# A decoder layer with feed-forward weights prepared in another order, and its causal attention restaged by one step

## The edit

The feed-forward chunks are loaded and split in an order of their own (LOAD_ORDER, HI_ORDER), between the last chunks of the second output projection; the ring has 11 buffers, and F.7 stands in the buffer of the keys. ScalarE's high parts of the second attention lie in earlier slots; GpSimd's order follows. In both attentions the first step of tile 1's output projection is put ahead of the last steps of tile 0. In the causal attention the exponentials lie one slot earlier, ahead of the high part of the next query tile, and maxima, values and most output steps one slot later. In the cross attention's scores the negated maxima are added by four matmuls of 512 columns ahead of the products, where eight of 256 came after them. The 24 matmuls named "before y", whose result is unused, go.

```diff
--- before.py
+++ after.py
@@ -45,9 +45,15 @@
                + [f"F.{i}" for i in range(O_CHUNKS)])
 CHUNK = {name: c for c, name in enumerate(CHUNK_NAMES)}
 CHUNKS = len(CHUNK_NAMES)
-RING = 10
-
-F_PLACE = {0: "C0", 1: "C1", 2: "H0", 3: "H1"}
+
+
+LOAD_ORDER = (CHUNK_NAMES[:CHUNK["O1.6"]] + ["F.0", "F.1", "O1.6", "O1.7", "F.4", "F.5", "F.6", "F.2", "F.3", "F.7"])
+HI_ORDER = (CHUNK_NAMES[:CHUNK["O1.6"]] + ["F.0", "O1.6", "F.1", "O1.7", "F.4", "F.5", "F.6", "F.2", "F.3", "F.7"])
+F_ORDER = [int(name[2:]) for name in HI_ORDER if name[0] == "F"]
+assert sorted(LOAD_ORDER) == sorted(HI_ORDER) == sorted(CHUNK_NAMES)
+RING = 11
+
+F_PLACE = {0: "C0", 1: "C1", 2: "H0", 3: "H1", 7: "K0"}
 PLACES = [f"R{i}" for i in range(RING)] + list(F_PLACE.values())
 PLACE, _ring = [], 0
 for _name in CHUNK_NAMES:
@@ -60,11 +66,11 @@
 LOADS = [len(b) + 1 for b in BEFORE]
 
 HI_FIRST = 6
-HI_AT = [dict(zip((3, 11, 13, 19), range(HI_FIRST, RING)))
-         | dict(zip((27, 29, 35, 37, 43, 45, 51, 53, 59, 61, 67, 75), range(RING, CHUNK["V1.0"]))),
-         dict(zip((3, 5, 11), range(CHUNK["Q1.2"], CHUNK["Q1.5"])))
-         | dict(zip((19, 21, 27, 29, 35, 37, 43, 45, 51, 53, 59), range(CHUNK["Q1.5"], CHUNK["F.0"])))
-         | dict(zip((67, 69, 75, 77, 83, 85), range(CHUNK["F.0"], CHUNK["F.6"])))]
+HI_SLOTS = [(3, 11, 13, 19, 27, 29, 35, 37, 43, 45, 51, 53, 59, 61, 67, 75),
+            (3, 5, 11, 13, 19, 21, 23, 27, 29, 35, 37, 43, 45, 51, 53, 59, 61, 67, 69, 75, 77)]
+HI_AT = [dict(zip(HI_SLOTS[0], HI_ORDER[HI_FIRST:CHUNK["V1.0"]])),
+         dict(zip(HI_SLOTS[1], HI_ORDER[CHUNK["Q1.2"]:CHUNKS - 1]))]
+assert [len(a) for a in HI_AT] == [len(a) for a in HI_SLOTS]
 
 CTX_AFTER = CHUNK["O0.3"]
 CONST_AFTER = CHUNK["O0.5"]
@@ -108,9 +114,12 @@
 
 
 OUT_AT = {64: [(0, 0)], 65: [(1, 0)], 66: [(2, 0)], 69: [(0, 1), (1, 1)], 72: [(2, 1), (3, 0)], 73: [(3, 1), (4, 0)],
-          78: [(4, 1), (5, 0)], 82: [(5, 1)], 83: [(6, 0), (6, 1)], 84: [(7, 0), (7, 1)]}
-TIMES = [Offsets(high=9, low=10, maxes=12, turn=15, scores=23, exps=26, pv=29, den=1, refine=5, high2=6, low2=7,
-                 out=OUT_AT),
+          78: [(4, 1), (5, 0)], 82: [(5, 1)], 83: [(0, 0), (0, 1)],
+          84: [(6, 0), (6, 1)], 85: [(7, 0), (7, 1)]}
+SECOND_TILE_AT = (84, 83)
+OUT_AT_CAUSAL = {sl + (sl >= 69 and sl not in (72, 73)): steps for sl, steps in OUT_AT.items()}
+TIMES = [Offsets(high=9, low=10, maxes=13, turn=15, scores=23, exps=25, pv=30, den=1, refine=5, high2=6, low2=7,
+                 out=OUT_AT_CAUSAL),
          Offsets(high=8, low=9, maxes=12, turn=15, scores=23, exps=25, pv=29, den=1, refine=4, high2=5, low2=6,
                  out=OUT_AT)]
 VALUE_STEPS = [{(7, 0): range(0, 4), (11, 0): range(4, 8), (15, 0): range(8, 10), (16, 1): range(10, 12),
@@ -126,7 +135,7 @@
 H0_AT, H1_AT = 5, 2
 SECOND_HALF_AT = [0, 2]
 
-WARM_UP = {"before x": 62, "x": 36, "before y": 24, "y": 16}
+WARM_UP = {"before x": 62, "x": 36, "before y": 0, "y": 16}
 
 
 def slot_task(sl, offset, length=1, step=1):
@@ -168,6 +177,7 @@
             c_raw.append(before_rounding(f"c_raw_{n}", [P, 2, D]))
             ct.append(sb(f"ct_{n}", [P, KT, T], FP32R))
         on = [sb(f"on_{n}", [P, UNITS, T], FP32R) for n in ("hi", "lo")]
+        k_raw = before_rounding("k_raw", [P, 2, D])
         keys = sb("keys", [P, NKV, 2, T], FP32R)
         v_sb = sb("v_sb", [P, TT, KV], FP32)
         part = [sb(f"part{i}", [P, 2, T], FP32R) for i in range(PARTS)]
@@ -217,12 +227,17 @@
             where, i = PLACE[c][0], int(PLACE[c][1:])
             if where == "R":
                 return whi[i][:, :], wlo[i][:, :]
-            t = (ct if where == "C" else ht)[i][:, :, :].rearrange("p k t -> p (k t)")
+            if where == "K":
+                t = keys[:, 0:4, :, :].rearrange("p u w t -> p (u w t)")
+            else:
+                t = (ct if where == "C" else ht)[i][:, :, :].rearrange("p k t -> p (k t)")
             return t[:, 0:D], t[:, D:2 * D]
 
         def raw_place(c):
 
             where, i = PLACE[c][0], int(PLACE[c][1:])
+            if where == "K":
+                return k_raw[:, 1, :]
             return wraw[i][:, :] if where == "R" else (c_raw if where == "C" else h_raw)[i][:, 1, :]
 
         heads = stack.enter_context(nc.psum_tensor("heads", [P, G, HALF], FP32))
@@ -335,7 +350,7 @@
 
             hi, raw = place(c)[0], raw_place(c)
             if CHUNK_NAMES[c][0] == "F":
-                engine.wait_ge(f_scaled, int(CHUNK_NAMES[c][2:]) + 1)
+                engine.wait_ge(f_scaled, F_ORDER.index(int(CHUNK_NAMES[c][2:])) + 1)
             else:
                 engine.wait_ge(raw_in[PLACE[c]], 16 * LOADS[c])
             copy(hi, raw).then_inc(hi_split[PLACE[c]], 1)
@@ -354,7 +369,7 @@
 
             def load_up_to(c):
                 while loaded[0] <= min(c, CHUNKS - 1):
-                    n = loaded[0]
+                    n = CHUNK[LOAD_ORDER[loaded[0]]]
                     held = CHUNK_NAMES[BEFORE[n][-1]] if BEFORE[n] else "-"
                     if held[0] in "QK" or (held[0] == "V" and held[3:] == "1"):
 
@@ -371,6 +386,9 @@
                     elif PLACE[n][0] == "H":
 
                         wait_full(sp, f"Q1.{UNITS - 1}")
+                    elif PLACE[n][0] == "K":
+
+                        sp.wait_ge(score_full, 2 * UNITS)
                     sp.dma_start(raw_place(n), chunks[n]).then_inc(raw_in[PLACE[n]], 16)
                     loaded[0] += 1
 
@@ -462,19 +480,16 @@
             for tt in range(TT):
                 added = nc.gpsimd.tensor_tensor(xres[:, tt, :], xres[:, tt, :], bo_sb[:, :], ALU.add)
             added.then_inc(bias_added, 1)
-            for c in range(CHUNK["Q1.2"], CHUNK["F.0"]):
+            for c in range(CHUNK["Q1.2"], CHUNK["O1.5"]):
                 split(c)
-
-            scale_f(0)
-            for i in range(O_CHUNKS - 2):
-                if i < O_CHUNKS - 3:
-                    scale_f(i + 1)
-                split(CHUNK[f"F.{i}"])
-            for i in range(O_CHUNKS - 2, O_CHUNKS):
-                scale_f(i)
-            split(CHUNK[f"F.{O_CHUNKS - 2}"])
+            for scaled, name in ((0, "O1.5"), (None, "F.0"), (1, "O1.6"), (None, "F.1"), (4, "O1.7"), (None, "F.4"),
+                                 (5, None), (6, "F.5"), (2, "F.6"), (3, "F.2"), (None, "F.3"), (7, "F.7")):
+
+                if scaled is not None:
+                    scale_f(scaled)
+                if name is not None:
+                    split(CHUNK[name])
             quantise_end(0)
-            split(CHUNK[f"F.{O_CHUNKS - 1}"])
             quantise_end(1)
 
         @block.scalar
@@ -541,7 +556,7 @@
                         act.wait_ge(norm_done, unit_of(attn, u) + 1)
                         nc.scalar.activation(on[0][:, u, :], obank[u % 2], ACT.Copy).then_inc(on_hi, 1)
                     if sl in HI_AT[attn]:
-                        split_hi(act, scalar_copy, HI_AT[attn][sl])
+                        split_hi(act, scalar_copy, CHUNK[HI_AT[attn][sl]])
 
             for row, src in ((0, bq2), (D // P, bk2)):
                 rows = src.rearrange("(c p) -> c p", p=P)
@@ -574,9 +589,8 @@
                 transposed_high("h", 1, half, ht)
             split_hi(act, scalar_copy, CHUNK["V1.1"])
             timeline(1)
+            split_hi(act, scalar_copy, CHUNK["F.7"])
             rsqrt_guess(NORM["y"])
-            split_hi(act, scalar_copy, CHUNK["F.6"])
-            split_hi(act, scalar_copy, CHUNK["F.7"])
             transposed_high("y", 0, 0, on)
             rsqrt_guess(NORM["y"] + 1)
             transposed_high("y", 0, 1, on)
@@ -973,16 +987,22 @@
                     for g in range(G):
                         nc.tensor.matmul(by_block_of_heads[:, g, 1, P:S], identb[:, :], mask_kq[:, :],
                                          start=True, stop=False)
+                else:
+                    for g in range(G):
+                        rows = slice(HD * g, HD * (g + 1))
+                        nc.tensor.matmul(by_block_of_heads[:, g, :, :], ones_r[rows, :],
+                                         mneg[n % 2][rows, :].unsqueeze(1).to_broadcast([HD, 2, S]),
+                                         start=True, stop=False, tile_position=(HD * g, 0))
                 for kt in (1, 0):
                     q0 = kt * P if causal else 0
-                    for i, (a, b) in enumerate(PRODUCTS + ((None, None),)):
+                    for i, (a, b) in enumerate(PRODUCTS + (((None, None),) if causal else ())):
                         for g in range(G):
                             rows = slice(HD * g, HD * (g + 1))
                             left = ones_r[rows, :] if a is None else keys[rows, u, b, kt * P:(kt + 1) * P]
                             right = mneg[n % 2][rows, q0:S] if a is None else q[rows, a, q0:S]
                             last = nc.tensor.matmul(by_block_of_heads[:, g, kt, q0:S], left, right,
-                                                    start=i == 0 and not (causal and kt),
```

(7 more changed lines are left out.)

## The computation

```python
# B=8, S=256, D=1024; 32 query heads, 8 key/value heads of 32
x = x + attn(layernorm(x), Wq, Wk, Wv, Wo)                      # rotary embedding, causal
x = x + xattn(layernorm(x), ctx, ctx, Wq, bq, Wk, bk, Wv, bv, Wo, bo)   # no mask
x = x + ffn(layernorm(x), weight, weight_scale)

def ffn(x, weight, weight_scale):
    xb = x.reshape(-1, K // 128, 128)
    s = max(abs(xb), axis=-1) / 448.0
    a = (xb / s).astype(float8_e4m3fn).astype(float32) * s     # a scale for each row and block of 128
    w_deq = weight * weight_scale                              # a scale for each block of 128 x 128
    return a @ w_deq.T
```

## Baseline

| | before |
|---|---|
| time, median of 3 runs | 266.14 us |
| the profiled execution's own time | 265.44 us |
| its span on the slowest core (core 2) | 263.7 us |
| spans of the 8 cores | 260.1 to 263.7 us |
| mean granted clock of core 2, of the others | 0.985, 0.993 to 1.000 |
| TensorE busy (matmuls) | 239.9 us, 91% |
| VectorE, ScalarE, GpSimd busy | 151.9, 113.8, 152.0 us |
| chain that ended last, by engine | TensorE 62%, VectorE 17%, ScalarE 10%, GpSimd 3% |

### One profiled run, no edit

The page is one execution under the profiler, slowest core; times in us unless marked ns, Lnnn a source line. Parts: engine busy times, 40 slices in busy tenths (PEclk is TensorE's granted clock), DMA queues, the critical chain, the costliest instruction groups (busy, mean ns, idle before and its releaser), DMA issues.

```text
span 263.7 us, 6235 instructions; the slowest of 8 cores (260.1 to 263.7 us)
## 1 busy us (share of the span) xinstructions
PE 239.9 (91%) x2651; PEld 198.5 (75%) x2651; DVE 151.9 (58%) x291; ACT 113.8 (43%) x180; POOL 152.0 (58%) x81
## 2 busy tenths in 40 slices
PE   2779999999999999899999999999999989699995
PEld 2769998778777767488998878877767468478783
DVE  2665755557666760562655455666663269998322
ACT  1372522645475436304376257666574732110000
POOL 4289573427697633005469955677679985581500
PEclk9999999999999999999999999999999999959999
DMA  6999322853112200029940642215071005000022
GB/s 135 334 332 295 144 71 91 262 183 143 36 48 82 80 4 2 0 79 272 307 144 0 241 159 82 82 25 217 2 263 62 0 2 159 0 0 2 0 80 80
DMA packets 9119, 29.66 MB, mean 113 GB/s; under 512 B 1146, under 2 KB 1540, under 8 KB 9092
## 3 DMA queue, kind: packets, MB, share of 16 engines
q1 hardware_dynamic: 8496, 28.22, 33.4%
q10 hardware_dynamic: 596, 1.05, 1.1%
HBM read 28.22 MB, written 1.05 MB: 111 GB/s over the span
## 4 chain that ended last, share of the span: by engine, by line
PE 62%; DVE 17%; ACT 10%; issue 4%; POOL 3%; DMA 3%; SPq 0%; ACTq 0%; DVEq 0%
PE acc L829 10%; PE acc L998 9%; PE acc L831 8%; PE acc L830 8%; PE heads L945 6%; ACT probs_a L525 4%; PE heads L983 4%; ACT probs_b L525 3%; PE heads L831 3%; PE heads L829 3%; PE heads L830 3%; DMA xres<-in_x 3%; DVE mx L756 2%; PE acc L959 2%; POOL w_raw L433 1%
## 5 line engine op out<-in xcount | busy, mean ns | idle before, releaser
L347 POOL TENSOR_TENSOR w_lo<-w_raw,w_hi 128x1024 fp32r<-128x1024 f32 x44 | 105.7, 2421 | 78.2 <-ACT w_hi L485 78.2
L485 ACT ACTIVATE w_hi<-w_raw 128x1024 fp32r<-128x1024 f32 x44 | 44.9, 1056 | 9.6 <-POOL w_raw L433 5.8
L756 DVE TENSOR_REDUCE mx<-heads 128x4 f32<-128x1024 f32 (+1 forms) x32 | 33.5, 1088 | 22.7 <-PE heads L950 13.2
L829 PE MATMUL acc<-ht_hi,w_hi 128*128 128x256 f32 x144 | 43.3, 301 | 0.0
L830 PE MATMUL acc<-ht_hi,w_lo 128*128 128x256 f32 x144 | 40.6, 282 | 0.0
L831 PE MATMUL acc<-ht_lo,w_hi 128*128 128x256 f32 x144 | 40.6, 282 | 0.0
L829 PEld LDWEIGHTS acc<-ht_hi,w_hi 128*128 128x128 f32 x144 | 27.3, 190 | 4.5 <-issue 3.3
L830 PEld LDWEIGHTS acc<-ht_hi,w_lo 128*128 128x128 f32 x144 | 27.4, 190 | 0.2
L831 PEld LDWEIGHTS acc<-ht_lo,w_hi 128*128 128x128 f32 x144 | 27.4, 190 | 0.0
L829 PE MATMUL acc<-w_hi,on_hi 128*128 128x512 f32 x44 | 18.7, 425 | 3.0 <-DVE on_lo L775 3.0
L525 ACT ACTIVATE probs_a<-heads 128x1024 f32<-128x1024 f32 (+1 forms) x16 | 13.8, 917 | 10.1 <-PE heads L983 6.7
(11 more groups left out here) (195 smaller groups left out, 506.2 us busy)
## 6 DMA issues: line engine op xcount, KB each, us to landing
w_raw<-in_chunks SPq DMA_DIRECT2D x44, 512.0 KB, 5.7
xres<-in_x SPq DMA_DIRECT2D x4, 256.0 KB, 5.8
c_raw_lo<-in_ctx SPq DMA_DIRECT2D x2, 512.0 KB, 7.4
out_x<-xres ACTq DMA_DIRECT2D x4, 256.0 KB, 2.0
bo_sb<-in_bo SPq DMA_DIRECT2D x1, 512.0 KB, 5.5
c_raw_hi<-in_chunks SPq DMA_DIRECT2D x1, 512.0 KB, 5.9
c_raw_lo<-in_chunks SPq DMA_DIRECT2D x1, 512.0 KB, 8.0
h_raw_hi<-in_chunks SPq DMA_DIRECT2D x1, 512.0 KB, 5.4
```

Of the source, the lines that this page charges most:

```text
L347: tensor_tensor(lo, raw_place(c), hi.bitcast(FP32), ALU.subtract).then_inc(lo_split[PLACE[c]], 1)
L485: return nc.scalar.activation(dst, src, ACT.Copy)
L756: nc.vector.reduce_max(mx[n % 2][:, qt, :].rearrange("p (g d) -> p g d", d=HD)[:, :, 0], by_block_of_heads[:, :, qt, 0:nk], AX.X).then_inc ...
L829: high = nc.tensor.matmul(dst, left[0], right[0], start=first, stop=False)
```

## A guess before measuring

TensorE, busy for 91% of the span, was taken as the bound, with gains only where it waits: 266.1 - 5.0 (turn to the feed-forward) - 3.0 (causal attention) + 1.5 (ScalarE) = 259.6 us, range 255.5 to 264.5 us.

## Measured

The edit saved 3.4% of the run time.

The changed kernel takes 257.13 us, the median of 4 runs (256.55 to 257.97). The kernel before, run beside it, takes 266.75 us (median of 4). The ratio is 0.966, with a 95% interval of 0.960 to 0.971: about 9.6 us less.

The account below looks back on a forecast made before the run.

Parts of the forecast that it names:

- at least 5.0 us of VectorE's chain: Turn to the feed-forward: three VectorE steps, 6.3 us in all, fall to 0.43 us or less each with GpSimd nearly done.
- That moved step by itself gains almost nothing: Output projection: taking tile 1's first step ahead of tile 0's last ones was put at almost no gain by itself.
- TensorE could follow: Turn to the feed-forward: dropped matmuls and the step taken out of tile 1 free TensorE earlier; no size of its own.
- 3.0 us out of waits of 3.3 us: Causal attention: exponentials first and maxima a slot later remove about 3.0 us of six waits of the maxima for exponentials.
- 1.5 us for ScalarE: Loss of 1.5 us: ScalarE stands still ahead of exponentials or denominators, for chunks GpSimd may not have scaled.
- the two chunks that the prediction named: F.6 and F.3, feed-forward chunks whose high parts ScalarE asks for when GpSimd may not have scaled them.
- The prediction's rival: ScalarE's holds delay the second attention beyond both gains, VectorE still collides with GpSimd: about 269 us; chance of slower 0.07.

## Review

### Why the prediction was right in its range and partly wrong in its terms

The forecast was 259.6 us with 255.5 to 264.5 us, and faster by over 1%. The time is 257.13 us against 266.75 us before (ratio 0.966). Below, stages are times between the same VectorE instructions in two kernels, as the median of the eight cores; they agree between cores to about 0.1 us where nothing collides.

**The main cause.** GpSimd no longer works while VectorE rounds tile 0 ahead of the feed-forward. In the kernel before, GpSimd scaled and split the last two feed-forward chunks from 220.6 us on, and three VectorE steps took 1.88, 2.11 and 2.33 us; in the changed kernel they take 0.21, 0.43 and 0.15. The stage from tile 0's first addition to its rounded half went from 15.38 to 9.85 us, 5.5 us less. With only the order in which the feed-forward chunks are loaded and split put back (with its buffers), the changed kernel took 263.07 us, 5.9 us more. That the collision and not the late landing does it was shown by adding three useless additions on GpSimd to the changed kernel: two of VectorE's steps took 2.43 and 2.22 us in place of 0.76 and 0.69, the stage grew by 3.5 us and the time by 3.0. The prediction said that at least 5.0 us of VectorE's chain would go once GpSimd was done earlier; that step was right.

The Trainium skill, on the page "SBUF — State Buffer", section "Who interferes with whom", has VectorE and GpSimd share a pair of ports under an exclusive lock held for a whole instruction. By the same section a VectorE instruction with two inputs in SBUF contends with a GpSimd instruction that reads SBUF, and one such as tensor_scalar can in a two-port mode. Whichever comes first blocks the other, and a tensor_reduce never takes part. The traces agree: two steps with one output per partition took 1.88 and 2.33 us and ended 0.02 us behind a GpSimd instruction, and the maxima by block stayed at 1.22 us under GpSimd's work. Which mode an instruction was in no run here shows.

**A second collision was missing from the sum.** The prediction had no term for the stage behind tile 0's rounding. In the kernel before, GpSimd split the last chunk there, for 2.4 to 2.9 us, while VectorE prepared tile 1. On six cores a step of 0.17 us took 1.0 us, on two cores one of 0.75 us took 2.6. TensorE then waited for VectorE's low part of the rounded half, 0.46 us where the clock was full and 1.57 us with the longer hold. In the changed kernel the split is done before. The last stage went from 29.3 to 28.5 us in the median, and from 30.7 on the two cores with the longer hold; with the old chunk order put back it was 30.7 on six cores.

**"That moved step by itself gains almost nothing" was wrong.** This is the step of the prediction that failed. It gave no reason for putting the gain of the moved step, tile 1's first output step ahead of tile 0's last ones, at nothing. The step fills TensorE's wait for the last normalised outputs (3.0 us before, 0.3 after). With it put back, tile 1's first addition in the causal part came 1.37 us later; the stage behind it stayed at 17.7 us, so this was not made up. At the turn to the feed-forward VectorE had been the bound, but once its chain is 5.5 us shorter, TensorE is: without the step its transposes come 1.5 us after the rounded half, and the last stage is 1.2 us longer. By stages that is 2.6 us; the time showed 1.0 us, in a scatter of about 1 us.

**The turn is a pair of bounds.** The prediction said that TensorE could follow, as the dropped matmuls and the moved step leave it free earlier. The runs speak for both. The new chunk order alone on the kernel before took 260.83 us; by stages it gained 4.1 us, since TensorE came to its transposes 2.8 us after the half was ready, behind the unused matmuls. There the last stage is 31.12 us. In the changed kernel with the moved step put back, and so without the matmuls, it is 29.75, and with the step moved too 28.54. The dropped matmuls were not tried by themselves: what they gave is the difference of two runs that also differ in the causal slots and the scores, and each of these, put back alone, left the last stage within 0.02 us.

**The causal attention was mis-sized.** Forecast were 3.0 us out of waits of 3.3 us. With the old slots put back the causal stage was 1.50 us longer, 1.1 us net of the later first maxima; the time, 257.39 us, could not tell the two kernels apart. The waits for exponentials did go, but 1.4 us of idle time stayed at the same matmuls, by the timeline for the low part of the next query tile, which is now made later, and the turned maxima waited 1.3 us in place of 0.4. Neither of these two causes was tried by itself.

**The loss on ScalarE did not come, though its wait did.** The prediction charged 1.5 us for ScalarE waiting for chunks that GpSimd had not scaled. In the changed kernel it did wait for F.6, one of the two chunks that the prediction named, once, 0.8 to 2.5 us by core (1.6 on the slowest), and yet the cross attention's stage was 71.75 to 71.82 us on all eight cores and 0.5 us shorter than before. ScalarE has slack there: its next exponentials waited another 1.9 us for TensorE. The chunk order alone gave 0.45 us of the 0.5, the matmuls of 512 columns 0.06. The prediction's rival, about 269 us, was not worked out from any row, and neither half of it came: the second attention was not delayed, and the collisions went.

**The clock** played a smaller part. In the kernel before, TensorE had waited 2.6 us at the turn, and on the slowest core the granted clock was 0.50, the level of 1.2 GHz, from 232 to 236 us; in the changed kernel it is 1.00 from 210 to 234 us. On that core the last stage was 30.9 us, 1.6 more than on the cores with the same hold of VectorE, and no more than that can be put down to the clock. Two other cores whose clock was at 0.50 for some 3 us lost nothing by it: 29.3 us, as on a core whose clock stayed at 1.00.

The stages add up to 5.5 us (rounding of tile 0), 1.1 (causal, net), 1.4 (to tile 1's first addition), 0.5 (cross attention) and 0.8 (last stage, the second collision), 9.3 us together, beside the measured 9.6; the forecast had 5.0 + 3.0 - 1.5 = 6.5 us. So the moved step, the second collision and the loss that did not come more than made up for the causal attention. That the time fell only 2.5 us below the forecast is in part luck: 1.9 us too much on the causal attention stood against 4.7 us too little on the other terms.

### What to carry to other kernels

Where a VectorE step is several times longer than its twin elsewhere, look at what GpSimd runs at that moment, and move GpSimd's work, not VectorE's. The profile counts the hold as busy time, so no view of waits shows it. When one engine's chain into a meeting point gets shorter, price the other engine's chain into it as well: a filler that was free there becomes the bound. And a wait taken from the releaser named by the profile is worth only the distance to the second-latest input.

### What the runs showed of the hardware that I had not expected

A VectorE step on one element per partition is held up as long as one of 512: 2.33 us in place of 0.15 for 128 x 1, and 2.11 in place of 0.43 for 128 x 512, both about as long as one GpSimd instruction on 128 x 1024 (1.92 to 2.4 us). A held step ends with the GpSimd instruction: steps of 1 or 8 elements per partition ended 0.02 to 0.04 us behind it, steps of 512 or 1024 elements 0.28 to 0.55 us. Between GpSimd's instructions VectorE gets in: under three additions of 1.9 to 2.2 us each, no step was held for longer than one of them. The hold works the other way too, and costs GpSimd less, as VectorE's steps are short: a scaling that began 0.02 us behind a VectorE step of 0.69 us took 2.45 us, where the next took 1.92, and a split that began 0.09 us behind one of 0.75 us took 2.93 us in place of 2.40.
